# Channel-mix squares shared out anew between GpSimd and VectorE, and three reorderings in the attention part of a language-model tower

## What was changed

All six squares of the first half of the tokens go to GpSimd. In the second half the even chunks stay squared by GpSimd, and for the odd ones VectorE multiplies the relu in `hid` by the ring bank in PSUM that the relu was taken from; the ring bank of such a chunk counts as free only after that product. On GpSimd the two subtractions that make the low parts of `in_w` are parted: the first stands between the two powers of the attention's normalisation and waits for the first normalised half, the second between the squares of the two halves; the second residual goes behind all squares. In the attention part VectorE scans the G denominator ahead of the argument of the S weights, ScalarE takes the S values ahead of the weight of the S centre, and TensorE adds the weight of the A centre to the A denominator ahead of the F numerator.

```diff
--- before.py
+++ after.py
@@ -166,7 +166,7 @@
         o_filled, o_freed = sem("o_filled"), sem("o_freed")
         ring_filled, relu_ready, gate_ready, gelu_ready = (sem("ring_filled"), sem("relu_ready"),
                                                            sem("gate_ready"), sem("gelu_ready"))
-        even_ready, odd_ready = sem("even_ready"), sem("odd_ready")
+        pool_squared, dve_squared = sem("pool_squared"), sem("dve_squared")
         last_filled = sem("last_filled")
         dve_step, act_step, pool_step = sem("dve_step"), sem("act_step"), sem("pool_step")
 
@@ -219,6 +219,8 @@
 
             kind, _, m = event.partition(".")
             h = int(kind[-1])
+            if event[:3] == "kf1" and int(m) % 2:
+                return dve_squared, int(m) // 2 + 1
             if kind[:2] == "kf":
                 return relu_ready, h * NH + int(m) + 1
             if kind[:2] == "in":
@@ -299,10 +301,10 @@
                     .then_inc(prod_ready, 1)
 
             def square(h):
-                for m in range(0, NH, 2):
+                for m in range(0, NH, 1 + h):
                     pool.wait_ge(relu_ready, h * NH + m + 1)
                     x = hid[:, m, half(h)]
-                    g.tensor_tensor(x, x, x, ALU.mult).then_inc(even_ready, 1)
+                    g.tensor_tensor(x, x, x, ALU.mult).then_inc(pool_squared, 1)
 
             g.memset(minus_half[:], -0.5).then_inc(pool_step, 1)
             pool.wait_ge(h0_cleared, 1)
@@ -331,12 +333,13 @@
             low_part(rf_w, raw_rf, rf_high, rf_low, 0)
             low_part(rf_w, raw_rf, rf_high, rf_low, 1)
             inv_sqrt("mix0")
+            pool.wait_ge(normed_ready, nth(LN, "mix0"))
+            low_part(in_w, raw_in, in_high, in_low, 0)
             inv_sqrt("mix1")
             square(0)
-            second_residual()
-            low_part(in_w, raw_in, in_high, in_low, 0)
             low_part(in_w, raw_in, in_high, in_low, 1)
             square(1)
+            second_residual()
             inv_sqrt("ffn0")
             inv_sqrt("ffn1")
 
@@ -465,10 +468,10 @@
             act.wait_ge(rec_filled, 1)
             take(rA[:], rec_a, func=ACT.Tanh, scale=0.5)
             decay_factors(2)
-            weights("S_centre")
             act.wait_ge(value_rec_filled, 1)
             take(vS[low, :], value_rec_b[low])
             take(vS[up, :], value_rec_b[low, ::-1])
+            weights("S_centre")
             weights("S")
             take(rB[low, :], value_rec_b[up, half(0)], func=ACT.Tanh, scale=0.5)
             take(rB[up, :], value_rec_b[up, half_rev(0)], func=ACT.Tanh, scale=0.5)
@@ -720,11 +723,12 @@
                     last = tile_mean(1, 2 * h + i, read[i])
                 variances(f"mix{h}", last)
 
-            def square(h):
+            def square_odd():
+
                 for m in range(1, NH, 2):
-                    dve.wait_ge(relu_ready, h * NH + m + 1)
-                    x = hid[:, m, half(h)]
-                    v.tensor_tensor(x, x, x, ALU.mult).then_inc(odd_ready, 1)
+                    dve.wait_ge(relu_ready, NH + m + 1)
+                    x = hid[:, m, half(1)]
+                    v.tensor_tensor(x, x, ring_bank(f"kf1.{m}")[:, 0:HT], ALU.mult).then_inc(dve_squared, 1)
 
             def gate_channel_mix(j):
 
@@ -813,8 +817,8 @@
             scan_den(0)
             scan_num(0)
             common_maximum_s()
+            scan_den(1)
             weight_argument("S")
-            scan_den(1)
             scan_den(2)
             scan_num(1)
             weigh_state_s(st_den, "S_den")
@@ -840,8 +844,7 @@
             doubled_residual(0)
             doubled_residual(1)
             split_low("mix1")
-            square(0)
-            square(1)
+            square_odd()
             channel_mix(0)
             normalise("ffn0")
             split_low("ffn0")
@@ -1029,7 +1032,9 @@
                 h, i = divmod(j, 2)
 
                 def squared(m):
-                    return (odd_ready if m % 2 else even_ready), h * NH // 2 + m // 2 + 1
+                    if h == 0:
+                        return pool_squared, m + 1
+                    return (dve_squared, m // 2 + 1) if m % 2 else (pool_squared, NH + m // 2 + 1)
 
                 pe.wait_ge(o_freed, nth(FREED, f"chan{i}" if h else f"attn{i}"))
                 ins = hidden_out(channel_bank(i), j, vf_w, which, None if i else squared)
@@ -1078,10 +1083,10 @@
             numerator_a(centre_a, first=True)
             pe.wait_ge(prod_ready, nth(POOL_PRODUCTS, "F_den"))
             add(den_bank["A"], eye, st_den[:, 0, :], first=True)
+            pe.wait_ge(w_ready, nth(WEIGHTS, "A_centre"))
+            add(den_bank["A"], eye, weight[:, WEIGHTS.index("A_centre"), :])
             pe.wait_ge(prod_ready, nth(POOL_PRODUCTS, "F_num"))
             numerator_a(st_num[:, 0, :])
-            pe.wait_ge(w_ready, nth(WEIGHTS, "A_centre"))
-            add(den_bank["A"], eye, weight[:, WEIGHTS.index("A_centre"), :])
             pe.wait_ge(prod_ready, nth(POOL_PRODUCTS, "G_den"))
             add(den_bank["A"], eye, st_den[:, 1, :], done=den_filled)
             pe.wait_ge(taken_ready, nth(TAKEN, "rB_rev"))
```

## What the kernel has to compute

```python
h = one_hot(x) @ table                       # (8, 512, 192)
x0 = layernorm(h)
# attention block
n = ln(x0, ln1_w, ln1_b)
k, v, sr = n @ Wk_a.T, n @ Wv_a.T, sigmoid(n @ Wr_a.T)
# forward state (af, bf, mf), backward state (ab, bb, mb), centre kk = k + u
M = max(mf, mb, kk)
ef, eb, ec = exp(mf - M), exp(mb - M), exp(kk - M)
y = (ef * af + eb * ab + ec * v) / (ef * bf + eb * bb + ec)
x1 = x0 + (sr * y) @ Wo_a.T
# channel mix, 768 hidden channels
n = ln(x1, ln2_w, ln2_b)
kf = square(relu(n @ Wk_f.T))
x2 = x1 + sigmoid(n @ Wr_f.T) * (kf @ Wv_f.T)
h = h + x2
# feed-forward block, 768 hidden channels
h = h + gelu(layernorm(h) @ in_weight.T + in_bias) @ out_weight
```

## Baseline

| What | Value |
|---|---|
| Time before, median of 3 runs | 78.53 us (78.47 to 78.66) |
| The profiled execution's own time | 79.0 us |
| Its span on the slowest core (the others 76.1 to 76.6) | 76.9 us |
| TensorE busy, matmuls | 68.5 us (89%) |
| VectorE busy | 50.9 us (66%) |
| ScalarE busy | 40.9 us (53%) |
| GpSimd busy | 35.1 us (46%) |
| Granted TensorE clock, all cores | 1.000 |
| VectorE squares (L727), 6 of them | 7.4 us, 1298 ns each on average |
| GpSimd squares (L305), 6 of them | 4.1 us, 701 ns each on average |

### Profiler output for the unedited kernel

How to read it: one execution, slowest core, us unless ns; L and a number is a source line. 1 busy time by engine, 2 the same in 40 slices (tenths; PEclk the granted TensorE clock), 3 DMA queues, 4 the chain that set the end, 5 groups by cost and what they waited for, 6 DMA issues and landing times.

```text
span 76.9 us, 1100 instructions; the slowest of 8 cores (76.1 to 76.9 us)
## 1 busy us (share of the span) xinstructions
PE 68.5 (89%) x365; PEld 54.5 (71%) x365; DVE 50.9 (66%) x124; ACT 40.9 (53%) x81; POOL 35.1 (46%) x39
## 2 busy tenths in 40 slices
PE   0199979999999899999999999999779999999960
PEld 0177745444443554779669999999579989999950
DVE  3440576969999999977988699999539536001110
ACT  6001006788999999999287786202030871770000
POOL 1088584049999989450307389992300300000000
PEclk9999999999999999999999999999999999999999
DMA  0965009799995000000000000000000000200111
GB/s 1 51 208 111 11 19 216 240 247 245 318 267 201 5 0 0 0 0 9 0 0 0 4 0 9 0 0 0 0 0 0 0 0 0 60 0 0 51 51 51
DMA packets 2581, 4.56 MB, mean 59 GB/s; under 512 B 640, under 2 KB 1607, under 8 KB 2576
## 3 DMA queue, kind: packets, MB, share of 16 engines
q1 hardware_dynamic: 2384, 4.40, 22.6%
q0 software_dynamic: 192, 0.10, 0.9%
HBM read 4.40 MB, written 0.39 MB: 62 GB/s over the span
## 4 chain that ended last, share of the span: by engine, by line
PE 44%; DVE 21%; POOL 12%; issue 9%; ACT 7%; DMA 2%; POOLq 0%; DVEq 0%
PE ps L1025 13%; DVE hid L727 9%; PE ps L925 8%; POOL h L311 4%; PE ps L992 3%; POOL rstd L259 2%; DMA ids<-in_ids 2%; PE ps L921 2%; PE ps L919 2%; PE ps L916 2%; PE ps L917 2%; PE ps L922 2%; PE ps L908 2%; DVE stats L526 2%; POOL st_num L293 2%
## 5 line engine op out<-in xcount | busy, mean ns | idle before, releaser
L942 PE MATMUL ps<-still 128*128 128x512 f32 x27 | 10.3, 530 | 3.5 <-DVE still L769 3.5
L942 PEld LDWEIGHTS ps<-still 128*128 128x128 f32 x27 | 6.7, 257 | 5.2 <-DVE still L769 3.5
L266 POOL TENSOR_TENSOR ln_rstd<-ln_arg,minus_half 128x2 f32<-128x2 f32 x4 | 2.9, 724 | 13.6 <-DVE ln_arg L547 13.6
L1025 PE MATMUL ps<-vf_w,hid 128*128 128x192 f32 x48 | 8.3, 326 | 0.0
L442 ACT ACTIVATE hid<-ps,vecs 128x256 f32<-128x256 f32 x12 | 5.7, 475 | 4.7 <-PE ps L922 3.5
L1025 PE MATMUL ps<-out_w,hid 128*128 128x192 f32 x48 | 8.1, 326 | 0.0
L1025 PEld LDWEIGHTS ps<-out_w,hid 128*128 128x128 f32 x48 | 7.8, 190 | 0.0
L1025 PEld LDWEIGHTS ps<-vf_w,hid 128*128 128x128 f32 x48 | 7.7, 190 | 0.0
L727 DVE TENSOR_TENSOR hid<-hid 128x256 f32<-128x256 f32 x6 | 7.4, 1298 | 0.0
L762 DVE TENSOR_TENSOR resid<-ps,resid 128x192 f32<-128x192 f32 x4 | 1.4, 358 | 9.0 <-PE ps L1025 9.0
L311 POOL DMA_INDIRECT h<-in_table,rows x4 | 4.2, 1056 | 3.9 <-issue 3.9
(11 more groups left out here) (174 smaller groups left out, 190.8 us busy)
## 6 DMA issues: line engine op xcount, KB each, us to landing
raw_kf<-in_w_kf SPq DMA_DIRECT2D x2, 384.0 KB, 4.5
raw_in<-in_w_in SPq DMA_DIRECT2D x1, 768.0 KB, 9.1
vf_w<-in_w_vf SPq DMA_DIRECT2D x1, 576.0 KB, 11.1
out_w<-in_w_out SPq DMA_DIRECT2D x1, 576.0 KB, 12.0
qkv_w<-in_w_qkv SPq DMA_DIRECT2D x1, 416.0 KB
out<-resid SPq DMA_DIRECT2D x4, 96.0 KB, 1.7
wo_w<-in_w_wo SPq DMA_DIRECT2D x1, 288.0 KB, 6.0
raw_rf<-in_w_rf SPq DMA_DIRECT2D x1, 192.0 KB, 5.6
```

The source lines that it names most:

```text
L942: mm(bank, still[:, 0:P], still[:], start=True, stop=True)
L1025: ins = mm(o, hid[:, m, j * P:(j + 1) * P], w[:, m, :], start=(m == 0), stop=(m == NH - 1))
```

## Expected

The prediction took VectorE to bound the channel-mix stretch before the first feed-forward transposes. It summed 78.53 - 0.9 us there, with 0 for the attention part, to 77.6 us, range 77.3 to 78.0.

## Timing with the edit

Faster: a run takes 1.1% less time than it did.

| What | Before | After |
|---|---|---|
| Time, median (same chip, 4 runs each) | 78.59 us | 77.75 us |
| Ratio after / before | | 0.9891 (95% interval 0.9858 to 0.9925) |
| Profiled execution, its own time / span | 79.0 / 76.9 us | 77.72 / 75.9 us |
| VectorE busy | 50.9 us | 44.6 us |
| GpSimd busy | 35.1 us | 35.7 us |

The kernel is faster by 1.1%, that is by 0.86 us (0.59 to 1.12 us, from the ratio and 78.59 us). The forecast was 77.6 us in a range of 77.3 to 78.0.

The account below looks back on a forecast made before the run.

Parts of the forecast that it names:

- VectorE's six squares bound the stretch: Channel mix before the first feed-forward transposes: squares hold VectorE from 44.61 to 52.02 us, second gate product only at 53.11.
- 0.9 us off the path: Channel mix: second gate product starts at 52.2 us, not 53.11; gain capped by TensorE's idle 0.93 us before the transposes.
- A product with one operand in PSUM takes 0.4 to 0.5 us beside a busy GpSimd: VectorE's three new 256-column products: not slowed by GpSimd, estimated from 0.69 us for 512 columns; last ends near 49.2.
- GpSimd has room: GpSimd: first in_w subtraction (2.0 us) fits its idle 3.39 us, three more squares of about 0.65 us, all done by 50.
- The attention part counts 0: Attention reorderings: work moves within a busy VectorE, and the B numerator still waits for the S product; gain 0.
- the first term: Channel mix: taking three squares off VectorE and giving the others a PSUM operand starts the second gate product 0.9 us earlier.
- Everything behind is TensorE work that moves along: After the second gate product: the remaining TensorE work shifts earlier together with it.
- The other side: Channel mix: new products taking 2.06 us would make the ring hold TensorE, giving 79.0 us; chance of slower 0.05.

## Afterwards

### Why the prediction was right, and which steps were off

The main cause of the measured 0.86 us (ratio 0.9891, 0.9858 to 0.9925) is that VectorE is free when TensorE fills channel outputs 0 and 1. Before, six squares held it until 52.02 us, because two of them took 2.06 and 2.03 us beside GpSimd's two subtractions of `in_w`. Afterwards the second gate product waits for TensorE and starts 0.81 us earlier against the channel matmuls. Three ways of getting VectorE free agree within their intervals: the squares' part of the change alone took 0.65 us off (0.39 to 0.91), taking away only GpSimd's subtractions with all six squares left on VectorE took off 0.80 us (0.27 to 1.35), and the change with its three products as ordinary squares took off 0.88 us (0.36 to 1.40). In the traces of all three the second gate product waits the same 0.80 us for TensorE.

Point by point:

- *VectorE's six squares bound the stretch, with the second gate product as the place where it comes late, and 3.09 us from there to the transposes.* Right. After the change this stretch is 3.11 us (51.78 to 54.89 us) and moved as a whole. But the number of squares was not what counted: with all six left on VectorE and only GpSimd's subtractions taken away, the second gate product waited for TensorE just the same.
- *0.9 us off the path.* Slightly too much: 0.79 us reached the transposes. The step took the gate product to start when the last matmul ends in the records; it starts 0.11 us after that (51.78 against 47.61 + 4.06 = 51.67 us), so 0.81 us was to be had. With it and the 0.02 us by which the stretch behind grew, TensorE's 0.93 us of idle time ahead of the transposes was not a gain in full: its weight loads there still wait 0.4 us where they waited 1.2 us.
- *A product with one operand in PSUM takes 0.4 to 0.5 us beside a busy GpSimd.* Right, 0.42 us, but not needed for the gain, as the run with ordinary squares showed. The traces show the difference: for 256 columns a square took 2.06 us beside a subtraction of GpSimd, and a product with one operand in PSUM took 0.42 us beside the same subtraction (45.85 to 46.27 us, the subtraction 45.14 to 46.99 us). On the eight cores of the three traces with such products all 72 started beside a GpSimd instruction, and each took 0.41 or 0.42 us.
- *GpSimd has room: the first subtraction fits ahead of the second power, and all squares are done by 50 us.* Right, and with more room than forecast: the subtraction took 1.83 us in place of 2.0 us, the squares 0.61 in place of 0.65 us, and the last ended at 48.7 us. GpSimd gains too from no longer meeting VectorE's SBUF squares: with ordinary squares in the changed kernel its three second-half squares take 2.30 us, with the PSUM products 1.75 us.
- *The attention part counts 0.* Wrong, by a small term: 0.13 us. The step said that the reordering moves work within a busy VectorE and leaves the S product where it is. But the argument of the S weights reads what VectorE's instruction before it, the common maximum of S, writes, and right behind it started 0.78 us after it; a scan put between starts after 0.66 us. The stretch from the common maximum up to the G numerator scan is 3.49 to 3.50 us on all eight cores in place of 3.63 to 3.64 us, and the S product follows. That 0.79 + 0.13 us comes to about the 0.9 us forecast for the first term alone is luck.
- *Everything behind is TensorE work that moves along.* Right up to VectorE's last addition, which starts 18.22 us behind the transposes in both traces. Behind it, no: the end of the span follows 2.8 us later in place of 2.5 us, and the time outside the span is 1.8 in place of 2.1 us. The forecast had neither, and they nearly cancel, which is luck too; the cause of both stays open.
- *The other side: slow products would hold the ring, and TensorE with it, for 79.0 us.* This did not happen in the changed kernel, where the products start right behind the relu. The mechanism is real, though: with the bank products put into the kernel before, behind its three slow first-half squares, TensorE waited 1.4 us for a ring bank and the kernel took 0.81 us more (0.26 to 1.37).

### What to carry to other kernels

If an instruction of VectorE takes several times what the same form takes elsewhere in the traces (here 2.06 us against 0.42 us), look at what GpSimd was doing at that moment; the cure may lie in GpSimd's long instruction rather than in the work of VectorE. Here leaving it out was enough; moving it alone was not measured. Moving a consumer so that it reads from PSUM also lengthens the life of that bank (with the cheap products alone TensorE waited 1.4 us for one): check what stands ahead of it in its engine's queue. And on a VectorE without idle time, an independent instruction between a producer and its reader can still save time, here 0.12 us (0.66 in place of 0.78 us from start to start).

### What the runs showed of the hardware

The VectorE squares with both operands in SBUF were not slowed in proportion to GpSimd's work; each ended about 0.28 us after the GpSimd instruction that was running when it started, whatever was left of that instruction. Before: 46.49 + 2.06 = 48.55 us, the subtraction 46.25 + 2.02 = 48.27 us; the next, 50.51 against 50.22 us. In the changed kernel with ordinary squares: 46.24 + 1.42 = 47.66 us, the subtraction 45.53 + 1.85 = 47.38 us. A square started later in the subtraction was the shorter for it, 1.42 us in place of 2.06. On the slowest cores of the four traces with such squares, all 17 that started beside a GpSimd instruction end 0.28 or 0.29 us behind it; the one that met none, in the kernel without the subtractions, took 0.41 us. On all eight cores of these traces the 136 that started beside one end 0.28 to 0.30 us behind it, and the eight that met none took 0.41 us. As 0.28 us is less than the 0.41 us of a square by itself, some 0.13 us of a square (an estimate, the difference) ran beside GpSimd. The other side paid too: GpSimd's squares took 0.79 us when they alternated with squares of VectorE, and 0.61 us on average in the changed kernel. One of them in the kernel before:

```profile
51.70 0.79 POOL L305 TENSOR_TENSOR hid<-hid 128x256 f32<-128x256 f32 x1
```
